# A reordered ramp: rotation on VectorE, zeros and Newton steps on GpSimd, early scores in four banks

**Trace summary.** One profiled execution on the slowest core, in us unless ns is written; L12 is line 12 of the kernel. 1 busy time (PEld: TensorE's weight loads), 2 busy tenths in 40 slices (PEclk: granted clock), 3 DMA queues, 4 the chain that ended last, 5 costly groups with the idle time before them and its releaser, 6 DMA issues.

```text
span 241.5 us, 5854 instructions
## 1 busy us (share of the span) xinstructions
PE 198.5 (82%) x1986; PEld 151.2 (63%) x1986; DVE 168.9 (70%) x501; ACT 125.1 (52%) x326; POOL 147.2 (61%) x358
## 2 busy tenths in 40 slices
PE   3659677399999999988987898969999589997742
PEld 3337434377777777766766576757887457785531
DVE  4799545768888888998386315358989478799631
ACT  3438122066777777766355636424343056787640
POOL 8446741396787878767875303153632267999972
PEclk9999985779999999999999979999999999999975
DMA  6860000000000000000000000000000000000112
GB/s 124 250 243 0 1 0 0 3 1 3 3 3 3 1 4 4 0 3 3 0 3 4 3 1 0 3 0 0 3 1 0 3 0 3 0 22 26 35 35 60
DMA packets 9914, 5.12 MB, mean 21 GB/s; under 512 B 3025, under 2 KB 9758, under 8 KB 9758
## 3 DMA queue, kind: packets, MB, share of 16 engines
q1 hardware_dynamic: 6494, 4.08, 5.5%
q10 hardware_dynamic: 3392, 0.68, 1.4%
HBM read 3.71 MB, written 1.05 MB: 20 GB/s over the span
## 4 chain that ended last, share of the span: by engine, by line
PE 53%; DVE 22%; POOL 12%; issue 5%; DMA 3%; ACT 2%; ACTq 1%; POOLq 0%; DVEq 0%
PE bank L1666 11%; DVE qkpad L1392 9%; PE bank L1675 7%; PE bank L1757 6%; PE bank L762 4%; PE bank L751 4%; PE bank L752 4%; PE bank L1734 4%; DMA xin<-in_x_dram 3%; PE bank L1698 3%; POOL rstd L472 2%; PE bank L737 2%; POOL qx L503 2%; POOL xs L526 2%; POOL res L514 2%
## 5 line engine op out<-in xcount | busy, mean ns | idle before, releaser
L1392 DVE TENSOR_REDUCE qkpad<-bank 128x4 f32<-128x512 f32 x64 | 41.2, 686 | 19.9 <-PE bank L1666 19.2
L1118 ACT ACTIVATE probs<-bank 128x512 f32<-128x512 f32 x64 | 34.8, 595 | 33.5 <-PE bank L1675 33.5
L1666 PE MATMUL bank<-kBD,qTs 32*128 32x256 f32 x256 | 40.4, 436 | 8.7 <-DVE modr L1342 4.3
L1675 PE MATMUL bank<-qTm,kBD 32*128 32x128 f32 x512 | 39.0, 292 | 1.1 <-ACT probs L1118 1.1
L1666 PEld LDWEIGHTS bank<-kBD,qTs 32*128 32x128 f32 x256 | 25.2, 203 | 16.0 <-DVE qkpad L1392 7.5
L1675 PEld LDWEIGHTS bank<-qTm,kBD 32*128 32x128 f32 x512 | 32.7, 194 | 2.1 <-ACT probs L1118 1.6
L984 POOL TENSOR_TENSOR partner<-qk,rope 128x96 f32<-128x96 f32 x30 | 13.5, 470 | 16.6 <-ACT qk L1163 16.6
L1698 PE MATMUL bank<-ident,qkpad 128*128 128x128 f32 x96 | 18.5, 308 | 2.4 <-DVE x L1437 2.4
L545 ACT ACTIVATE th<-bank 128x256 f32<-128x256 f32 x24 | 9.2, 384 | 19.1 <-PE bank L737 8.9
L1757 PE MATMUL bank<-probs,vpad 128*32 128x128 f32 x512 | 18.4, 285 | 0.3 <-ACT probs L1118 0.3
L1698 PEld LDWEIGHTS bank<-ident,qkpad 128*128 128x128 f32 x96 | 12.3, 157 | 9.1 <-issue 8.4
(11 more groups left out here) (234 smaller groups left out, 527.5 us busy)
## 6 DMA issues: line engine op xcount, KB each, us to landing
gate<-in_cond_dram SPq DMA_DIRECT2D x1, 1024.0 KB, 4.3
out_dram<-res SPq DMA_DIRECT2D x8, 128.0 KB, 1.8
xin<-in_x_dram ACTq DMA_DIRECT2D x2, 256.0 KB, 5.5
xin<-in_x_dram SPq DMA_DIRECT2D x1, 512.0 KB, 5.8
ada_n<-in_L_cond_ada_w_dram SPq DMA_DIRECT2D x1, 256.0 KB, 6.3
w_n<-in_L_cond_w_dram SPq DMA_DIRECT2D x2, 128.0 KB
qkv_n<-in_L_cond_qkv_w_dram SPq DMA_DIRECT2D x1, 192.0 KB, 4.7
w_n<-in_L_cond_w_dram SPq DMA_DIRECT2D x1, 170.5 KB
```

The lines of the kernel that those rows point to most:

```text
L1118: q.activation(probs[2 * r + i][:, :, :, :].rearrange("p f a t -> p (f a t)"), bank[E_BANK[i]][:, :], ACT.Exp, scale=SCALE).then_inc(s_p, 1)
L1392: q.tensor_reduce(out_, bank[S_BANK[i]][:, :].rearrange("p (f a t) -> p f a t", f=2, a=2), X_AXIS, ALU.max, negate=True).then_inc(s_max, 1)
L1666: last = q.matmul(bank[S_BANK[i]][:, f * 2 * T:(f + 1) * 2 * T], qTs[b % 2][rows, f, :], kBD[b % NKB][rows, f, :, :].rearrange("p a t -> p ...
L1675: last = q.matmul(bank[E_BANK[i]][:, (2 * f + k) * T:(2 * f + k + 1) * T], kBD[t % NKB][rows, f, k, :], qTm[t % 2][rows, f, :], start=True ...
```

**Starting point.**

| what | value |
|---|---|
| median of 3 runs | 243.66 us (242.99 to 245.1) |
| the profiled execution | 243.22 us, span 241.5 us |
| busy, share of the span | PE 82%, DVE 70%, POOL 61%, ACT 52% |
| mean granted TensorE clock | 0.946 |
| chain that ended last | PE 53%, DVE 22%, POOL 12% |

**Reference program.**

```python
h = modulate(rmsnorm(x, norm1_w), sh_msa, sc_msa)
qkv = (h @ qkv_w.T).reshape(B, N, 3, H, D)
q, k, v = (qkv[:, :, 0], qkv[:, :, 1], qkv[:, :, 2])
q = rmsnorm(q, q_norm_w)
k = rmsnorm(k, k_norm_w)
q_r, k_r = apply_rope3d(q[..., :ROPE_DIM], k[..., :ROPE_DIM], positions)
...
attn = jnp.einsum('bnhd,bmhd->bhnm', q, k) * scale
attn = jax.nn.softmax(attn, axis=-1)
o = jnp.einsum('bhnm,bmhd->bnhd', attn, v).reshape(B, N, C)
...
x = x + g_msa * o
h2 = modulate(rmsnorm(x, norm2_w), sh_mlp, sc_mlp)
ff = jax.nn.silu(h2 @ w1.T) * (h2 @ w3.T) @ w2.T
x = x + g_mlp * ff
```

**Patch.** VectorE rotates sequences 0, 1 and 2 (`TURNED` from 1 to 3) and no longer fills value tiles nor does Newton steps; GpSimd fills all eight value tiles and does the Newton steps of both early pairs. The second score round of sequences 0 and 1 goes to banks 2 and 3, those of the exponentials, and both rounds of sequence 0 are issued as one piece. The fronts of 4 and 5 come ahead of the first scores, the weights' transpositions all use bank 5, the modulations use bank 1 and their first copy stands early, and the last copies (`gates`) stand at the end of the ramp. The loop is unchanged.

```diff
-HEAD_B, MID_B, TURNED, EARLY = 4, 8, 1, 2
+HEAD_B, MID_B, TURNED, EARLY = 4, 8, 3, 2
...
+        def score_bank(b, r, i):
+            return bank[(E_BANK if b < EARLY and r == 1 else S_BANK)[i]]
...
# GpSimd
-            for k, tile in enumerate(vpad[VP_V:]):
-                q.memset(tile[:, :], 0.0).then_inc(seeded_g, 1)
+            values_seeded(0)
...
+            values_seeded(NVP // 2)
             g.wait_ge(pv_a, A_SIN)
             rope_part(g, q, 1, pv_g)
...
             input_rstd(slice(HEAD_B, MID_B), V_MSMID)
+            rsqrt_of_heads(1)
             g.wait_ge(pv_g, N_ROPE)
             g.wait_ge(rope_v, N_ROPE_V)
-            turned_partner(1)
-            turned_own(1)
-            added(1)
-            turned_partner(2)
-            turned_own(2)
-            added(2)
             turned_partner(3)
             turned_own(3)
+            added(3)
             rsqrt_of_heads(3)
             normed(2)
-            added(3)
             normed(3)
...
# ScalarE
             modulated_input(3)
-            first_modulations()
             squares(2)
             queries_keys(2)
             values(2)
+            modulated_input(4)
+            first_modulations()
             squares(3)
             queries_keys(3)
             values(3)
+            modulated_input(5)
+            squares(4)
+            queries_keys(4)
+            values(4)
+            weights(P_W1, bank[P_BANK][:, 0:FC * 128], w1T[:, :], 1.0)
+            squares(5)
+            queries_keys(5)
+            values(5)
+            weights(P_W3, bank[P_BANK][:, 0:FC * 128], w3T[:, :], 1.0)
             silu_input()
...
+            queries_and_max(0)
             input_squares(slice(MID_B, B), ld_x)
-            front(4)
-            weights(P_W3, bank[3][:, 0:FC * 128], w3T[:, :], 1.0)
-            queries_and_max(0)
-            front(5)
...
# VectorE
             mean_squares(slice(HEAD_B, MID_B), A_MID, V_MSMID)
-            values_seeded()
...
             seeds(1)
-            early_rsqrt()
-            early_normed(0)
-            early_normed(1)
+            early_turned(1)
+            v.wait_ge(p_rstd, 2)
+            input_normed(4)
+            input_normed(5)
+            early_turned(2)
             square_sums(2)
             square_sums(3)
             seeds(3)
+            other_modulations()
+            square_sums(4)
+            early_normed(0)
+            early_normed(1)
             keys_apart(0)
             queries(0)
-            v.wait_ge(p_rstd, 2)
-            input_normed(4)
+            keys_apart(1)
+            queries(1)
             rowmax(0, 0, 0)
             rowmax(0, 0, 1)
-            keys_apart(1)
-            queries(1)
             rowmax(0, 1, 0)
             rowmax(0, 1, 1)
-            input_normed(5)
             rowmax(1, 0, 0)
             rowmax(1, 0, 1)
-            square_sums(4)
+            square_sums(5)
             keys_apart(2)
             queries(2)
             rowmax(1, 1, 0)
             rowmax(1, 1, 1)
+            seeds(5)
             input_normed(6)
             mean_squares(slice(MID_B, B), A_SQUARES, V_MSREST)
-            square_sums(5)
-            seeds(5)
-            other_modulations()
             input_normed(7)
+            gates()
...
# TensorE
+            def early_scores(b, rs):
+                for f in range(2):
+                    for r in rs:
+                        for i in range(2):
+                            row = 32 * (2 * (1 - r) + i)
+                            rows = slice(row, row + 32)
+                            last = q.matmul(score_bank(b, r, i)[:, f * 2 * T:(f + 1) * 2 * T], qTs[b % 2][rows, f, :],
+                                            kBD[b % NKB][rows, f, :, :].rearrange("p a t -> p (a t)"), start=True, stop=True)
+                            if f == 1:
+                                last.then_inc(scored(b, r, i)[0], 1)
...
+            input_turned(4)
             prepare_modulations()
-            prepare_hidden(5, w1_n)
-            prepare_outputs()
-            queries_and_keys(0)
-            input_turned(4)
-            round_(-2, 0)
-            prepare_hidden(3, w3_n)
-            queries_and_keys(1)
-            queries_keys_values(4)
-            round_(-2, 1)
-            input_turned(5)
-            round_(-1, 0)
-            queries_and_max(0)
-            queries_keys_values(5)
-            queries_and_keys(2)
-            round_(-1, 1)
-            e.wait_ge(pv_a, A_DONE)
-            e.wait_ge(pv_v, V_MODR)
+            input_turned(5)
+            queries_keys_values(4)
+            prepare_hidden(w1_n)
+            queries_keys_values(5)
+            queries_and_keys(0)
+            e.wait_ge(pv_a, A_W1)
+            prepare_hidden(w3_n)
+            e.wait_ge(s_kq, 1)
+            e.wait_ge(pv_v, V_MODR)
+            e.wait_ge(pv_a, A_ADA)
+            early_scores(0, (0, 1))
+            queries_and_keys(1)
+            e.wait_ge(pv_a, A_W3)
+            prepare_outputs()
+            e.wait_ge(s_kq, 2)
+            e.wait_ge(s_max, 2)
+            early_scores(1, (0,))
+            e.wait_ge(pv_a, A_DONE)
+            queries_and_max(0)
+            early_scores(1, (1,))
+            queries_and_keys(2)
```

More of the change, by code:

```diff
@@ L179, in dit_then_linear_attention @@
         nt = sb("nt", [128, 2, 2 * H])
-        nt_early = sb("nt_early", [128, 2, 2 * H])
         three_halves = sb("three_halves", [128, 2, 2 * H])
@@ L269, in dit_then_linear_attention @@
         h_ad = sem("h_ad")
-        h_newton = sem("h_newton")
+        h_s0 = sem("h_s0")
+        h_s1 = sem("h_s1")
         h_nm = sem("h_nm")
@@ L378, in dit_then_linear_attention @@
         N_ROPE, N_ROPE_V = 8, 4
[L379 to L384, removed]
+        H_ROT = 3
+        P_COND, P_ADA1, P_MOD, P_QKV, P_ADA, P_MODS, P_PAR, P_W1, P_W3, P_W2, P_BIAS, P_LIN = range(1, 13)
+        A_SQUARE, A_QKV, A_MID, A_SIN, A_ADA, A_W1, A_W3, A_TANH, A_DONE, A_SQUARES, A_OUTW = 1, 2, 3, 4, 5, 6, 7, 8, 10, 11, 12
+        V_COND, V_ADA1, V_MS, V_MOD, V_QKW, V_ANG, V_MSMID, V_MODR, V_MSREST, V_MODS, V_LIN, V_BIAS, V_DONE = (
             2, 3, 5, 8, 9, 18, 20, 22, 24, 29, 33, 39, 40)
@@ L394, in table, with early @@
             return rope[:, b, 2 * DH * kind:2 * DH * (kind + 1)].rearrange("p (s d) -> p s d", s=2)
+        def early(tile, width):
+            return tile[:, 0:2 * H * width].rearrange("p (h d) -> p h d", d=width)
         def rope_part(eng, q, s, sm):
@@ L404, in rope_part, with scored @@
                 q.tensor_tensor(rope[:, :, other + k:other + ROPE:2], signed, w_other, ALU.mult).then_inc(sm, 1)
+        def score_bank(b, r, i):
+            return bank[(E_BANK if b < EARLY and r == 1 else S_BANK)[i]]
+        def scored(b, r, i):
+            if b < EARLY:
+                return ((s_s0, s_s1), (h_s0, h_s1))[r][i], b + 1
+            return (s_s0, s_s1)[i], ROUNDS * b + r - 1
         def front_bank(b):
@@ L943, in _, with values_seeded @@
                             pattern=[[DH, H], [0, DH]], channel_multiplier=-1).then_inc(consts, 1)
-            for k, tile in enumerate(vpad[VP_V:]):
-                q.memset(tile[:, :], 0.0).then_inc(seeded_g, 1)
-                g.wait_ge(seeded_g, 2 * k + 1)
-                sides = tile[:, :].rearrange("p (a c) -> p a c", a=2)[:, :, 0:8 * VSTEP].rearrange("p a (i c) -> p a i c", c=VSTEP)
-                q.memset(sides[:, :, :, DH:DH + 1], 1.0).then_inc(seeded_g, 1)
+            def values_seeded(first):
+                for k in range(first, first + NVP // 2):
+                    q.memset(vpad[k][:, :], 0.0).then_inc(seeded_g, 1)
+                    g.wait_ge(seeded_g, 2 * k + 1)
+                    sides = vpad[k][:, :].rearrange("p (a c) -> p a c", a=2)[:, :, 0:8 * VSTEP].rearrange("p a (i c) -> p a i c", c=VSTEP)
+                    q.memset(sides[:, :, :, DH:DH + 1], 1.0).then_inc(seeded_g, 1)
+            values_seeded(0)
             def input_rstd(rows, ready):
@@ L992, in turned_own @@
                 g.wait_ge(s_qk, b + 1)
-                if b == TURNED + 2:
-                    g.wait_ge(h_nm, EARLY)
                 q.tensor_tensor(heads(rot[b % 2][:, :, :]), heads(qk[b % NQK][:, :, :]),
@@ L1005, in rsqrt_of_heads @@
                 for k in range(3):
-                    done = NEWT * (j - 1) + 4 * k
+                    done = NEWT * j + 4 * k
                     q.tensor_tensor(t_, y_, y_, ALU.mult).then_inc(s_newton, 1)
@@ L1028, in normed @@
                     return
-                g.wait_ge(s_newton, NEWT * (b // 2))
-                g.wait_ge(s_ad, b - TURNED + 1)
+                g.wait_ge(s_newton, NEWT * (b // 2 + 1))
+                if b < TURNED:
+                    g.wait_ge(h_ad, b + 1)
+                    turned = early(th[b], DH)
+                else:
+                    g.wait_ge(s_ad, b - TURNED + 1)
+                    turned = rot[b % 2][:, :, :]
                 wait(g, s_tp, b - NKB + 1)
                 if b == EARLY:
```

(52 more changed lines are left out.)

**Predicted.** No engine is full in the ramp (11 to 46.1 us); a chain of waits along VectorE, then between TensorE and VectorE, bounds it. Loop 7 us sooner, 1.5 given back: 243.7 - 5.5 = 238.2 us, range 234.8 to 242.0.

**Outcome.** Run time went down by 3.2%.

The changed kernel took 237.02 us (median, 235.16 to 237.59), the kernel before 244.32 us in the same series (its three runs above and a fourth): 7.3 us less, ratio 0.968 with a 95% interval of 0.961 to 0.975. In each series some executions of the kernel before took 244.7 to 245.2 us, at a mean clock of 0.90 to 0.91 where it is listed, and the others 240.7 to 243.9 us, so its median moves by up to 0.9 us between series. The profiled execution took 235.16 us, its span is 233.4 us.

The account below looks back on a forecast made before the run.

Parts of the forecast that it names:

- The zeros come off VectorE, 2.2 us: Start of the ramp: VectorE no longer zero-fills four value tiles, so value copies and fronts of sequences 1 to 5 come 2.2 us earlier.
- A Newton pair costs 4.7 us on GpSimd, and the first keys are ready at about 22 us, hardly sooner: Ramp: the pair takes 4.7 us on GpSimd against 3.8; first keys at about 22 us, behind the fronts of 4 and 5.
- No front interrupts the exchange: Ramp after the first keys: no front stands between TensorE's score rounds and VectorE's maxima, one source of the 7 us gain.
- The modulations are ready early: End of the ramp: modulations no longer copied last, which had left TensorE four idle microseconds; part of the 7 us gain.
- The term of the four banks: Early scores: both rounds of sequence 0 run at once in four banks, 2 to 4 us in one piece.
- The term given back: Loop's start: VectorE still has some 3.5 us of seeds, squares and gates before its first maximum, giving back 1.5 us.
- the same half clock as before: Loop's start: TensorE's clock was at half speed there in the old kernel and was expected to be so again.
- The forecast way to be slower: Larger idle pieces on TensorE prolong the half clock some five loop steps at about 1.6 us each: 246 us; slower chance 0.05.

**Why the prediction was right in the time and wrong in part of its reasons.**

The main cause of the measured 7.3 us is two parts of the change together: the second early score rounds in banks of their own, and the new division of work between VectorE and GpSimd. With both undone, and every other part of the change left in, the kernel took 243.14 us, a ratio of 1.000 (0.996 to 1.004) to the kernel before, which took 243.4 us in that series. With only the banks undone it took 239.1 us, with only the division undone 238.8 us, with nothing undone 237.0 us. So both parts are worth 6.1 us together; of the other 1.2 us, 0.9 us is the median of the kernel before, which was 244.3 us in the first series.

How the 6.1 us divide is less sure. By the medians one part undone costs 2.1 us (banks) or 1.8 us (division), far less than half of both. By the ratios to the kernel before of the same series it is 1.9% and 1.8% singly and 3.2% together, and by the start of step 2 in the profiled executions 2.4 us and 3.8 us singly and 6.6 us together, so nearly the sum. So the medians say that either part does a share of the other's work, and the other two readings say that it hardly does; that stays open.

- **238.2 us were forecast, 237.0 us measured**, within the range. The forecast sum was 7 us at the loop's start less 1.5 us given back, so 5.5 us. In the traces TensorE starts the loop 9.7 us sooner (36.48 us in place of 46.14) and step 2 of it 6.6 us sooner (53.05 in place of 59.69), so 3.0 us are given back. Both terms were too small, and that the errors of 2.7 and 1.5 us offset each other in part is luck.
- **"The zeros come off VectorE, 2.2 us": right.** VectorE's rope work starts at 12.60 us in place of 14.63 us.
- **"A Newton pair costs 4.7 us on GpSimd, and the first keys are ready at about 22 us, hardly sooner": right.** It took 5.05 us (15.79 to 20.84 us), the keys were normalised by 23.36 us in place of 23.45 us, and VectorE waited 1.49 us for the squares of sequence 4, which now stand ahead of them in VectorE's program.
- **What followed from that was weighed wrongly.** A first key no sooner than before looks like a division of work that brings nothing. But in the new order the fronts of sequences 4 and 5 stand ahead of the first keys. With the old division of work in that order the queries of sequence 0 are in place at 28.8 us, 3.9 us later than in the changed kernel. On the old order the new division moved that mark only from 25.8 to 23.7 us, and the median by 1.1 us, which is not clear of the scatter.
- **"No front interrupts the exchange" (of TensorE's score rounds and VectorE's maxima) failed as a reason.** With the fronts of 4 and 5 put back between the rounds the kernel took 235.8 us, no slower than the changed kernel. TensorE still waited there for VectorE (0.98 us ahead of the first round of sequence 1). From the first queries to the loop's start it took 12.0 us, beside 11.6 us in the changed kernel, though at a better clock, so a small cost of the fronts is not excluded.
- **"The modulations are ready early" failed too.** The four microseconds in which TensorE stood idle ahead of the old loop were read as time to be had. With the loop held until the last modulation was copied, TensorE stood idle for 5.7 us and the kernel took 236.4 us. The second round of the loop needs maxima that VectorE takes only after its own leftover work (seeds, squares, copies of the modulations), which ends at 39.7 us in the changed kernel and at 39.2 us with the loop held.
- **The term of the four banks was mis-sized.** I put both rounds of sequence 0 at 2 to 4 us. Sixteen matmuls took 1.15 us at the full clock and 2.09 us at the half clock; a round of eight took 1.13 and 2.08 us. The second round costs next to nothing there: a round fills two of four groups of 32 rows, the piece all four. The Trainium skill ("TensorE: Matmul & The Clock Gate", Part 3, on packing small matmuls) says that matmuls on different row groups run at the same time in one array; these rows agree. Without the banks the stretch from first queries to loop start is 15.7 us, with them 11.6 us (12.7 us with the old division, where the piece fell in a half clock), so they are worth 3.0 to 4.1 us up to the loop's start and 2.4 to 2.8 us at step 2.
- **The term given back was mis-sized.** Of the 3.0 us, 1.0 us is VectorE's leftover work ahead of the second round (the lead falls from 9.7 to 8.6 us). The other 2.0 us are TensorE's, between the second round and step 2. The forecast was the same half clock as before; in the changed kernel it ran from 30 to about 47 us and so 11 us into the loop, and in the kernel before it ended at about 52 us, 6 us into the loop. In that stretch one front's matmuls took 1.58 us in place of 0.84 us, and the 32 matmuls of the weighted values 1.86 us in place of 1.01 us, 1.6 us of the 2.0. The loop from step 2 on is unchanged, as forecast: the lead stays 6.6 us over the next 70 us.
- **The forecast way to be slower, a half clock that lasts five steps further into the loop and costs 8 us, is there but small**: it lasted 5 us further and cost about 2 us.

What the order of the rest is worth by itself is 0 in time (243.1 us beside 243.4 us), made of three pieces: 2.9 us later first queries, 4.6 us less from there to the loop, 1.7 us more in the first two steps. Not tried: the four banks on the old order, alone or with the new division. Whether the 7.3 us need the new order at all is therefore open; the early fronts and the early start of the loop, each undone alone, are not needed.

**What to carry to other kernels.**

An idle stretch of the busiest engine is worth little if the next thing it needs waits for another engine's leftover work, as the second round of the loop did here: follow the second wait, not the first. Where small matmuls take turns with a reduction that reads their banks, look for unused banks and unused row groups at the same time: here the second round then cost 0.02 us. Undo parts singly and together: here each single undoing cost about 2 us by the medians, both together 6.1 us, and two parts that looked like the reason cost nothing. Before such numbers are added up, look at how far the same program scatters: here 0.8 us on a mark of the ramp, and 0.9 us on the median of the kernel before.

**What the runs showed of the hardware.**

The three seed operations of VectorE on 128x64 elements took 0.45, 0.65 and 0.61 us while GpSimd rotated a sequence, and 0.19, 0.20 and 0.20 us while GpSimd stood idle. The six other kernels split the same way: about 0.2 us each in the four in which GpSimd had nothing to do just then, 0.44 to 0.65 us in the two in which it rotated. So the new division saves 1.1 us there beside the work that it moves. The Trainium skill ("SBUF — State Buffer", on the two separate sides of SBUF) calls the port pair shared by VectorE and GpSimd an exclusive lock held for a whole instruction, where VectorE works in a two-port mode or reads two inputs from SBUF; the direction agrees, and the runs don't test the lock itself.

The end of a half clock did not follow from how early TensorE had work. In the changed kernel TensorE worked from 36.5 us on and the clock was full again only at about 47 us; in the kernel that stood still from 33.5 to 39.2 us it was full at 42.7 us. These are one profiled execution each, and about 0.6 us of the 4 us were there before the wait.

The clock differs between executions of the same program. Up to the loop the changed kernel and the one with the loop held are the same program. The clock from 21 to 24 us was 0.60 in the one and 1.00 in the other, and the queries of sequence 0 were in place at 24.91 and 24.11 us:

```profile
21.00:24.00 3.00, 3.00 (x13) 2.07 (x11) 1.75 (x4) 1.99 (x7) 2.76 (x7) 0.60 0.00 0
```

```profile
21.00:24.00 3.00, 1.93 (x12) 1.08 (x10) 2.51 (x5) 2.60 (x9) 2.84 (x7) 1.00 0.00 0
```

The Trainium skill ("TensorE: Matmul & The Clock Gate", Part 1) says that the point of the change varies from run to run. These rows agree with it.
